# Filler products at each item's head and on the diagonal, and operands padded from 24 and 25 to 32 rows, in the first attention of a four-part transformer block

**Profiler page.** One profiled execution on the slowest core, in us unless ns is written; L12 is line 12 of the kernel. 1 busy time (PEld: TensorE's weight loads), 2 busy tenths in 40 slices (PEclk: granted clock), 3 DMA queues, 4 the chain that ended last, 5 costly groups with the idle time before them and its releaser, 6 DMA issues. The chain is left out here.

```text
span 2264.3 us, 33048 instructions
## 1 busy us (share of the span) xinstructions
PE 1992.0 (88%) x9629; PEld 1142.3 (50%) x9660; DVE 1350.8 (60%) x2232; ACT 1319.3 (58%) x2661; POOL 766.3 (34%) x705
## 2 busy tenths in 40 slices
PE   5788888888888886967999999999999999998798
PEld 2332222332222234744666666666666666666675
DVE  6767776760000017655777777767777777773665
ACT  1233333335555545743777787777778787775176
POOL 1100000000000014730555455555545545554176
PEclk8555555555555557976999999999999999999899
DMA  8202000000000000000000000000000000002200
GB/s 277 66 1 66 1 1 1 1 1 0 1 0 1 0 0 10 0 5 3 10 11 11 13 12 11 12 8 12 13 8 12 13 10 13 10 10 73 86 1 19
DMA packets 53534, 45.46 MB, mean 20 GB/s; under 512 B 36848, under 2 KB 42864, under 8 KB 52848
## 3 DMA queue, kind: packets, MB, share of 16 engines
q1 hardware_dynamic: 53392, 43.97, 6.3%
HBM read 27.83 MB, written 17.83 MB: 20 GB/s over the span
## 5 line engine op out<-in xcount | busy, mean ns | idle before, releaser
L208 POOL TENSOR_TENSOR lo<-pb,hi 128x512 fp32r<-128x512 f32 (+3 forms) x432 | 523.3, 1224 | 562.5 <-ACT hi L199 562.4
L632 ACT ACTIVATE a_p<-banks 128x512 f32<-128x512 f32 (+3 forms) x640 | 306.4, 533 | 462.1 <-PE banks L787 457.7
L306 ACT ACTIVATE pb<-banks 128x512 f32<-128x512 f32 (+3 forms) x640 | 341.2, 533 | 218.2 <-PE banks L343 100.2
L409 PE MATMUL banks<-hi,b_v 128*66 128x512 f32 (+3 forms) x1280 | 461.8, 368 | 0.8 <-POOL lo L208 0.6
L243 DVE TENSOR_REDUCE mpart<-banks 128x1 f32<-128x512 f32 (+3 forms) x640 | 374.1, 605 | 137.4 <-PE banks L360 97.0
L684 DVE TENSOR_REDUCE a_mpart<-banks 128x2 f32<-128x1024 f32 (+4 forms) x320 | 325.5, 1061 | 131.5 <-PE banks L762 76.9
L343 PE MATMUL banks<-b_q,b_k 128*128 128x512 f32 (+7 forms) x1280 | 373.5, 373 | 13.7 <-ACT pb L306 8.7
L199 ACT ACTIVATE hi<-pb 128x512 fp32r<-128x512 f32 (+3 forms) x640 | 358.2, 560 | 0.0
L787 PE MATMUL banks<-a_q,a_k 25*128 25x512 f32 (+3 forms) x640 | 284.2, 710 | 51.7 <-ACT a_p L632 47.4
L607 POOL TENSOR_SCALAR_AFFINE_SELECT a_p<-a_p 128x256 f32<-128x256 f32 x128 | 52.3, 408 | 734.3 <-ACT a_p L632 734.3
L787 PEld LDWEIGHTS banks<-a_q,a_k 25*128 25x128 f32 x640 | 119.5, 287 | 323.2 <-issue 216.9
(11 more groups left out here) (121 smaller groups left out, 2346.6 us busy)
## 6 DMA issues: line engine op xcount, KB each, us to landing
att_b<-b_att SPq DMA_DIRECT2D x64, 128.0 KB, 2.0
pb<-att_b SPq DMA_DIRECT2D x16, 512.0 KB, 3.4
qk_stacks<-a_part SPq DMA_DIRECT2D x24, 256.0 KB, 3.8
a_q<-qk_stacks SPq DMA_DIRECT2D x16, 256.0 KB, 5.2
a_k<-qk_stacks SPq DMA_DIRECT2D x16, 256.0 KB, 5.7
b_wh<-in_w_heads SPq DMA_DIRECT2D x17, 128.0 KB, 2.1
a_tables<-in_cos SPq DMA_DIRECT2D x1, 1024.0 KB, 5.3
a_tables<-in_sin SPq DMA_DIRECT2D x1, 1024.0 KB, 7.4
```

The lines of the kernel that those rows point to most:

```text
L208: where.tensor_tensor(g.lo[:, n % NB, off:C], g.pb[:, n % NB, off:C], g.hi[:, n % NB, off:C].bitcast(F32), ALU.subtract)\
L306: nc.scalar.activation(g.pb[:, n % NB, off:C], self.st[n % 2][:, off:C], ACT.Exp, scale=self.D ** -0.5).then_inc(self.exp_done, 1)
L409: mm = nc.tensor.matmul(self.pv[j % 2][0:v.shape[1], off:C], v, e, start=kt == 0 and i == 0, stop=n == LAST_UNIT[j] and i == len(prods) - ...
L632: nc.scalar.activation(self.p[:, n % self.NBUF, i, off:C], self.s[u % self.SCORES][:, off:C], ACT.Exp, scale=DA ** -0.5).then_inc(self.exp ...
```

**Old kernel.**

| what | value |
|---|---|
| time, median of three | 2262.69 us |
| time of the profiled execution | 2266.05 us |
| span of the profiled execution | 2264.3 us |
| mean granted TensorE clock over the span | 0.793 |
| TensorE products busy | 1992.0 us, 88% |
| VectorE busy | 1350.8 us, 60% |
| ScalarE busy | 1319.3 us, 58% |
| GpSimd busy | 766.3 us, 34% |

**Reference program.**

```python
def _L0_attn_a_ref(x, Wqkv, bqkv, Wproj, bproj):      # N_HEAD = 16, x is (1, 2048, 128)
    ...
    q, k, v = jnp.split(x @ Wqkv + bqkv, 3, axis=-1)  # then to (B, H, T, D), D = 8
    q, k = _rope(q, ROPE_THETA), _rope(k, ROPE_THETA)
    scores = jnp.einsum('bhqd,bhkd->bhqk', q, k) * D ** (-0.5)
    scores = jnp.where(causal[None, None], scores, -jnp.inf)
    weights = jax.nn.softmax(scores, axis=-1)
    out = jnp.einsum('bhqk,bhkd->bhqd', weights, v)
    ...
    return out @ Wproj + bproj

x = x + _L0_attn_a_ref(_layernorm(x, axis=-1), ...)   # the part that the change touches
x = x + _L0_ffn_ref(_layernorm(x, axis=-1), ...)
x = x + _L0_attn_b_ref(_layernorm(x, axis=-1), ...)
x = x + _L0_ffn_ref(_layernorm(x, axis=-1), ...)
```

**Modification.** Three things. (1) Every score and maximum product reads 32 rows of its stack in place of 25 and 24; the rows behind the three slots are filled with zeros for q, and with one row of ones and seven of zeros for k, so that they add nothing but the maximum's row. (2) Ahead of the first maximum job of each item TensorE makes ten products of the bf16 identity with a 512-column bf16 mask into the bank that the job then overwrites. (3) In the steps that hold the value products of a diagonal tile, the first 0, 1, 2 or 3 maximum jobs (by how many tiles are left out) get one such product each. A maximum job that lies in no such step gets none.

```diff
     KM = 3 * DA
-    KB = KM + 1
+    ROWS = 32
+    WARM = 10
...
         self.first_max, self.last_max = [jobs[0] for jobs in maxima], [jobs[-1] for jobs in maxima]
+        self.warm = {job: self.WARM for job in self.first_max}
+        for n in self.DIAGONAL:
+            step = [job for jobs in self.at[self.HG * (n + self.LAG):self.HG * (n + self.LAG + 1)] for job in jobs]
+            for job in [job for job in step if job[0] == "max"][:self.offset(n) // P]:
+                self.warm[job] = self.warm.get(job, 0) + 1
...
             if job == self.first_max[c]:
                 pe.wait_ge(self.staged[j][gr], 32)
+            for i_warm in range(self.warm.get(job, 0)):
+                nc.tensor.matmul(self.m[m % self.SLOTS][:, 0, :], g.identb, g.masks4, start=True, stop=True)
...
-                    rows, out = slice(32 * (2 * p + i), 32 * (2 * p + i) + self.KM), self.m[m % self.SLOTS][:, i, :]
+                    rows, out = slice(32 * (2 * p + i), 32 * (2 * p + i) + self.ROWS), self.m[m % self.SLOTS][:, i, :]
...
-        rows = slice(32 * i, 32 * i + self.KB)
+        rows = slice(32 * i, 32 * i + self.ROWS)
...
-                    sp.dma_start(att.stacks[which, :, att.KM:, :], t["ones"]).then_inc(att.filled, 16)
+                    sp.dma_start(att.stacks[which, :, att.KM:, :], t["pads"][which]).then_inc(att.filled, 16)
...
+    pads = np.zeros((2, H, 32 - 3 * DA, T), np.float32)
+    pads[1, :, 0] = 1
...
-        "ones": np.ones((H, 32 - 3 * DA, T), np.float32),
+        "pads": pads,
```

More of the change, by code:

```diff
@@ L567, in sync_load @@
             for i in range(self.HG):
-                sp.dma_start(self.q[gr][32 * i + self.KM:32 * i + self.KB, j * C:(j + 1) * C].bitcast(F32)
+                sp.dma_start(self.q[gr][32 * i + self.KM:32 * i + self.KM + 1, j * C:(j + 1) * C].bitcast(F32)
                                  .rearrange("p (t q) -> p t q", q=P),
```

**Predicted.** TensorE at half clock was taken to bound the first attention. Savings of 80 us in the first part, 140 in the second and about 10 before make 230, 2033 us; three quarters counted, 2095 us, range 2025 to 2335.

**After the run.** Slower: a run takes 2.1% more time than it did.

The changed kernel takes 2314.99 us, the median of four runs between 2301.55 and 2317.27; the kernel before takes 2263.6 us (2260.18 to 2267.73). The ratio is 1.0214, with a 95% interval from 1.017 to 1.0258: slower by 51 us, where 2095 us, faster by 168, was forecast. The change did raise the clock, but for short stretches only.

The account below looks back on a forecast made before the run.

Parts of the forecast that it names:

- the padded products hold the clock: First attention: once ten full-array products raise the clock, products padded to 32 rows keep it up; 230 us less, 2033 us.
- I count three quarters of the gain: Whole kernel: three quarters of the 230 us counted, since a clock that falls in the second part stays down; 2095 us.
- the 140 us expected of the second part: First attention, 500 to 835 us: at full clock ScalarE binds, some 195 us in place of 335, 140 less.
- the first part, expected 80 us shorter: First attention, 100 to 500 us: at full clock VectorE binds, some 320 us in place of 400, fillers hidden, 80 less.
- the rival: First attention: clock falls back as soon as fillers end, their 90 us are added; about 2335 us, 0.31 chance of slower.
- The fillers' number and price: First part: about 210 fillers at about 0.43 us each at half clock, 90 us if the clock stays down.
- The next limits at full clock: First attention: VectorE binds the first part with about 290 us of work, ScalarE the second with about 170 us.

**Why the prediction was wrong.**

The prediction had TensorE as the limit of the first attention at half clock. It put the fillers at 90 us if the clock stayed down, and hid them in TensorE's idle time if it rose and was held. For that case it expected 230 us back, 80 in the first part (in which maxima are still made), 140 in the second (scores, exponentials and values alone) and 10 ahead, and it counted three quarters of that, which is 172 us and gives 2090 rather than the 2095 it stated. It named a clock that falls back when the fillers end as the way to the other side, with 2335 us and a chance of 0.31 that the kernel would be slower.

**The main cause of the measured outcome.** The 214 fillers occupy TensorE, the engine that sets the pace, for about 90 us (81.5 us in 194 of 214 records), and the full clock that comes with 14 of the 16 bursts of ten lasts 3 to 24 us each time, so only about 39 of those 90 us come back. In the first part TensorE's busy time went from 387.7 to 440.0 us and its idle time from 84 to 88 us, so what the fillers added was not hidden in idle time. This is shown by taking them out: with the padding and no filler the kernel takes 2260.8 us, with the ten fillers at each head 2299.1 us, with the single ones on the diagonals as well 2315.0 us, and before the change it took 2263.6 us.

**The step that failed** is that the padded products hold the clock, and with it "I count three quarters of the gain". Between 50 and 600 us the mean clock went from 0.50 to 0.59, which is 99 us of 550 at full clock. Between 600 and 800 us, where there is no filler, it stayed at 0.50, so the 140 us expected of the second part came to 7, and the first part, expected 80 us shorter, grew by 56. The direction of the padding was right: with the fillers but 24 and 25 rows the kernel takes 2333.9 us and has some 66 us at full clock in place of 99. With fillers the padding is worth 19 us, and alone about 4, far from the hold that the forecast needed. The trace of before already spoke for the rival. In its windows of 50 us from 100 to 850 us TensorE was busy 81 to 87% at 0.50 throughout, with products of 24 and 25 rows and with value products that use 9 columns, and 32 rows is a small step from there. Nothing in it showed a clock held by such products, so counting on three quarters of the gain had no ground in the trace.

**What was right.** The fillers' number and price: 214 in the trace where about 210 were counted, and 81.5 us in 194 records, so about 90 us in all. The next limits at full clock: between 245 and 250 us, at 1.00, VectorE is busy 5.00 of 5 us, and between 570 and 580 us ScalarE 8.26 of 10. The size of the second part's gain: in one run with scores that read all 128 rows, and no filler, the clock was 1.00 for the whole of it and it took 209 us, where 195 had been forecast and 320 was measured before. The first part's 80 us were not tested: no run held the clock through it without more TensorE work of its own.

**The rival's number**, 2335 us, was 20 us too high. It allowed only a little to come back at each head. What came back was 39 us, some 4 of them the padding's alone: ten fillers take 4.45 us at half clock and 2.33 at full clock, and the products in the stretches behind them run faster too, up to VectorE's limit.

**What stays open** is why full clock lasts 3 us around one burst, 14 us around another and does not come with a third, and so why the padded products do not hold it. The prediction laid it to their few rows. A rival is the short waits that full clock itself brings once VectorE is the limit: between 240 and 245 us TensorE was busy 2.82 of 5 us. Against gaps as the whole cause stands that TensorE at 0.50 was busy 49.37 of 50 us in the kernel with scores over 128 rows, and at 1.00 only 3.24 of 6 us in one stretch of the kernel with the padding alone, but no run separates the two.

**What to carry to other kernels.**

A clock that a burst raises is worth only what the ordinary products behind it can hold: before paying for bursts, look for a stretch of the trace in which products of that shape ran at full clock, and where there is none, count the fillers at their full price and most of the gain as lost. Fillers on the engine that already sets the pace are a sure cost for a doubtful gain. Better is to give the needed products the shape that holds the clock, where they do not lose their overlap by it: reading 128 rows brought the part with scores and values from 320 to 209 us, and cost the part where maxima ran beside the scores 86 us. That was one run of a kernel that computes another result; a version with the right result was not tried.

**What the runs showed of the hardware.**

- The granted clock did not follow TensorE's busy time. In one kernel it was 0.50 (1.2 GHz) with TensorE busy 49.37 of 50 us and 1.00 (2.4 GHz) with 45.60 of 50 us. What differed was the products: in the second case nearly all of them read 128 rows, in the first many read 32. That the rows are the cause is not shown; value products over 128 rows, mixed with scores over 25, stayed at 0.50. The Trainium skill, page "TensorE: Matmul & The Clock Gate", section on the HAM clock gate, says that the clock is set by how busy the engine has been recently. The rise behind a burst agrees with this trace; busy time as the profile counts it does not, and the measurement decides.
- Reading 32 rows in place of 24 and 25 let the clock rise now and then with no filler at all: for some 3 us at 305 and 319 us and some 7 us at 828 us, where the kernel before stays at 0.50 from 45 to 870 us.
- Products over all rows but only 32 columns of weights raised the clock as much as full ones: 0.59 between 50 and 600 us with either, and 2315.5 against 2315.0 us.
- A product over all rows between two 32-row products costs more than its columns: 0.75 us for a filler and a score at full clock, where a filler in a burst takes about 0.22. The Trainium skill, page "TensorE: Matmul & The Clock Gate", section on packing small matmuls, says that a weight load overlaps running matmuls only where the row groups differ. The pair fits: the score's weights are loaded at 803.78 us, 0.31 us after the filler starts, and the next filler's at 804.21, 0.42 us after the score starts. The burst does not: its ten fillers each load weights over the same rows and still follow one another after 0.22 us, and there the measurement decides.
- Equal bursts did very unequal things: around the one of 235 us the clock stayed full for some 14 us, around the one of 559 us for some 24, around most others for 3 to 7, and around those of 55 and 454 us not at all.
